# Five more fill products ahead of the first loads, and both cosine sums ahead of the weight scaling on GpSimd

**Profile.** The page is one execution under the profiler, slowest core; times in us unless marked ns, Lnnn a source line. Parts: engine busy times, 40 slices in busy tenths (PEclk is TensorE's granted clock), DMA queues, the critical chain, the costliest instruction groups (busy, mean ns, idle before and its releaser), DMA issues.

```text
span 110.5 us, 1884 instructions; the slowest of 8 cores (109.2 to 110.5 us)
## 1 busy us (share of the span) xinstructions
PE 101.7 (92%) x678; PEld 87.3 (79%) x678; DVE 81.2 (73%) x225; ACT 69.9 (63%) x146; POOL 22.2 (20%) x36
## 2 busy tenths in 40 slices
PE   5996999979899999899989999999999997999991
PEld 5993769879687998897867667777787795999990
DVE  5479887898999999898519939958776774483442
ACT  5003789486887999898056379684463915775740
POOL 7024008903398800000016200000000000200000
DMA  2999999999600000000000000000000000000000
GB/s 25 274 236 372 297 302 336 350 305 332 268 28 6 3 0 0 0 0 6 0 0 0 3 0 0 0 0 6 0 0 0 0 0 0 0 0 6 0 0 24
DMA packets 1704, 8.78 MB, mean 79 GB/s; under 512 B 192, under 2 KB 576, under 8 KB 1312
## 3 DMA queue, kind: packets, MB, share of 16 engines
q1 hardware_dynamic: 1552, 8.61, 24.8%
q10 hardware_dynamic: 144, 0.07, 0.3%
HBM read 8.61 MB, written 0.07 MB: 79 GB/s over the span
## 4 chain that ended last, share of the span: by engine, by line
PE 46%; DVE 31%; DMA 6%; ACT 5%; issue 5%; POOL 3%; SPq 1%; DVEq 0%; ACTq 0%
DVE amax L1034 7%; PE ps L617 7%; PE ps L625 6%; DMA ctxT<-ctxT_dram 6%; DVE max_cols L1122 4%; PE ps L524 3%; PE ps L525 3%; PE ps L526 3%; PE ps L533 3%; POOL xs L271 3%; PE ps L534 3%; PE ps L535 3%; DVE act L1055 2%; PE ps L316 2%; DVE act L1082 2%
## 5 line engine op out<-in xcount | busy, mean ns | idle before, releaser
L316 PE MATMUL ps<-ones 128*128 128x128 f32 x220 | 29.2, 293 | 1.3 <-POOL minus_half L243 1.3
L316 PEld LDWEIGHTS ps<-ones 128*128 128x128 f32 x220 | 28.3, 209 | 1.4 <-POOL minus_half L243 1.3
L839 ACT ACTIVATE E<-ps 128x512 f32<-128x512 f32 x16 | 9.7, 604 | 7.4 <-PE ps L526 6.7
L1131 DVE TENSOR_TENSOR P_lo<-E,P_hi 128x512 fp32r<-128x512 f32 x16 | 10.9, 689 | 4.1 <-ACT P_hi L841 3.9
L855 ACT ACTIVATE hid<-ps,small 128x128 f32<-128x128 f32 x32 | 9.1, 368 | 4.4 <-PE ps L617 4.4
L1122 DVE TENSOR_REDUCE max_cols<-ps 128x1 fp32r<-128x1024 f32 x8 | 9.4, 1217 | 2.8 <-PE ps L490 2.8
L617 PE MATMUL ps<-x4T,w 128*128 128x128 f32 x64 | 8.6, 278 | 0.4 <-DVE x4T L1181 0.4
L625 PE MATMUL ps<-w,hid 128*128 128x128 f32 x64 | 8.3, 275 | 0.0
L617 PEld LDWEIGHTS ps<-x4T,w 128*128 128x128 f32 x64 | 7.8, 192 | 0.6 <-DVE x4T L1181 0.6
L1034 DVE TENSOR_REDUCE amax<-ps 128x1 f32<-128x512 f32 x12 | 7.9, 688 | 0.0
L625 PEld LDWEIGHTS ps<-w,hid 128*128 128x128 f32 x64 | 7.7, 192 | 0.0
(11 more groups left out here) (211 smaller groups left out, 223.6 us busy)
## 6 DMA issues: line engine op xcount, KB each, us to landing
w<-w_dram SPq DMA_DIRECT2D x2, 2048.0 KB, 22.8
watt<-watt_dram SPq DMA_DIRECT2D x1, 1792.0 KB, 13.3
wf<-wf_dram SPq DMA_DIRECT2D x1, 576.0 KB, 7.8
xs<-x_dram SPq DMA_DIRECT2D x2, 256.0 KB, 5.8
b<-b_dram SPq DMA_DIRECT2D x1, 512.0 KB, 26.4
ctxT<-ctxT_dram SPq DMA_DIRECT2D x1, 384.0 KB, 7.1
ctx<-ctx_dram SPq DMA_DIRECT2D x1, 384.0 KB, 13.7
small<-small_dram SPq DMA_DIRECT2D x1, 88.0 KB, 13.4
```

The costliest lines, as they stand in the source:

```text
L316: mm(ps[:, bank, 0:P], ones[:, :], ones[:, :], start=True, stop=True)
L839: i = af(E[:, t, :], o, ACT.Exp, scale=SM_SCALE)
L1131: v.tensor_tensor(P_lo[:, t, :], E[:, t, :], P_hi[:, t, :].bitcast(fp32), ALU.subtract).then_inc(lo_dve, 1)
```

**Timings so far.**

| | us |
|---|---|
| time, median of 3 runs | 112.29 (111.94 to 112.58) |
| time of the profiled execution | 112.28 |
| its span on the slowest core, core 5 | 110.5 |
| spans of the other cores | 109.2 to 110.1 |
| busy on core 5: TensorE | 101.7 (92%) |
| busy on core 5: DVE | 81.2 (73%) |
| busy on core 5: ScalarE | 69.9 (63%) |
| busy on core 5: Pool | 22.2 (20%) |

**Task.**

```python
x = x + _L0_xattn_ref(_layernorm(x), ctx_768, ...)  # cosine of every token with every context row
x = x + _L0_ffn_ref(_layernorm(x), ...)             # quantised gated feed-forward
x = x + _L1_xattn_ref(_layernorm(x), ctx_768, ...)  # 8-head cross attention
x = x + _L1_ffn_ref(_layernorm(x), ...)             # mixture of 8 experts, top 2

def _L0_xattn_ref(visual_features, text_features, Wv, bv, Wt, bt):
    v = jnp.einsum('bsd,hd->bsh', visual_features, Wv) + bv
    t = jnp.einsum('bsd,hd->bsh', text_features, Wt) + bt
    dots = jnp.einsum('bih,bjh->bij', v, t)
    vn = jnp.linalg.norm(v, axis=-1)
    tn = jnp.linalg.norm(t, axis=-1)
    denom = jnp.maximum(vn[:, :, None] * tn[:, None, :], EPS)
    return dots / denom
def act_qdq(x):     # one scale for the whole tensor, over all tokens of all batch elements
    scale = jnp.maximum(jnp.max(jnp.abs(x)) / qmax, 1e-12)
    return jnp.clip(jnp.round(x / scale), -qmax - 1.0, qmax) * scale
```

**Change tried.** The fill products ahead of the first loads become 23, from 18. On Pool the sum of the second half of the cosines comes before the first scaling of weights, and the three scalings follow one another.

```diff
-        WARM = {"first loads": 18, "second layer norm": (4, 4), "token integers": 7, "up scale": 6,
+        WARM = {"first loads": 23, "second layer norm": (4, 4), "token integers": 7, "up scale": 6,
...
             add_cosines(0)
-            back_to_scale(0)
             add_cosines(1)
-            back_to_scale(1)
-            back_to_scale(2)
+            for w in range(3):
+                back_to_scale(w)
```

**Estimate beforehand.** The prediction took the first 26 us to be bound by work chained across engines, through the text product on TensorE. Fills, plus 0.6 to 0.7 us, and Pool's order, minus 0.1, gave near plus 0.55: 112.85 us, range 112.2 to 113.4.

**After the run.** Slower: a run takes 0.86% more time than it did.

The kernel became slower: 113.31 us (median of 10, 113.05 to 113.63) against 112.34 us (median of 10, 111.86 to 114.28). The ratio is 1.0086, 95% interval 1.0063 to 1.0110. The span of the slowest core in the profiled execution is 111.5 us, on core 5 again; the other cores lie between 110.8 and 111.3.

What follows compares the result with a forecast made beforehand.

Steps and rivals of the forecast that it cites:

- the term for Pool's order: Behind the second cosine half, summing before scaling weights was to save perhaps 0.1 us.
- Fills: Ahead of the text product on TensorE, five more fill products cost 1.2 to 1.3 us, delaying core 5 by 0.6 to 0.7.
- as was worked out for core 5: Fills end at about 9.5 us instead of 8.27, so the text product starts 0.6 to 0.7 us later than 8.84.
- 111.1 us: Where cores 5 and 2 were both to end after the longer fills; core 2's span was 0.4 us shorter before.
- the earlier sum: Pool's sum of the second cosine half starts some 0.35 us earlier when put ahead of scaling; perhaps 0.1 us is kept.
- the weights come later to TensorE: First weights scaled about 1 us later; their transposes and fills hold TensorE to about 23.5 us.

**Why the prediction had the direction, and missed a term.**

The kernel went from 112.34 to 113.31 us, +0.97 us, where 112.85 was forecast. The main cause, somewhat more than half, is the five extra fill products: with them alone the kernel took 112.94 us against 112.38, +0.56 us. The rest is the new order on Pool, which lengthened the way from the second cosine half to the first maximum from 7.78 to 8.17 us on every core, +0.39 us. Together that is 0.95 us. The split is no sharper than the interval of the first part, 0.54 to 1.05 us. The forecast fell 0.46 us short, and the term for Pool's order makes up for that: -0.1 us was forecast and +0.39 measured.

**Fills: right in what they do, and partly lucky in the size.** The prediction said that TensorE runs ten more matmul rows ahead of the text product, and that the text and everything behind it moves by what lies beyond the landing of the context: 0.6 to 0.7 us on the slowest core, 1.2 us on a core whose fills ended just as the text started. With the fills alone, the time rose by 0.56 us by the medians, and the mean span over all cores rose by 0.73 us (110.52 against 109.79). On the slowest core of the profiled execution, the text before the change waited 0.57 us for the context, so part of the fills fell into time that was idle anyway. That the delay goes through in full is shown by cutting each core's span at the starts of three instructions: 9.55 to 9.59 us from the text product to the second cosine half, and 84.2 to 84.5 us from the first maximum to the end, in all runs and on all cores. Another five fills added 1.26 us, with no idle time left to hide in.

The latest text product of the eight cores started at 9.46 us with the fills alone against 8.84 before, 0.62 us later, as was worked out for core 5. The cores it was worked out on did otherwise. On core 5 the fills were to end at 9.5 us; they ended at 8.12 us with the fills alone and at 9.21 us with the whole change. On core 2 the text was to start 1.2 us later; it started 0.74 and 0.63 us later. How long the fills take differs between the cores and from run to run (see the last section), so the hit on the slowest core is in part luck. The prediction's own numbers also do not meet at 111.1 us: core 2, at 110.1 us and 1.2 us later, would have ended at 111.3. The profile after the change by itself would have misled on core 5: there the text waited 0.27 us for a context that landed later in that execution, so its line names the load, not the fills.

**Pool's order: the step that failed.** The prediction took the earlier sum as a small gain, 0.1 us kept of 0.35, because the weights come later to TensorE and its transposes and fills would hold the tokens back. It was a loss of 0.39 us, and by another way. The sum came 0.29 us earlier, near the 0.35. The first scaling came 1.72 us later against the second cosine half (1.99 us behind its start instead of 0.27), not about 1 us. TensorE's fills behind the weights ended 5.1 us behind that start (23.09 and 1.06, less 19.03), which is where the prediction had them. But TensorE was not what held back: before it turned the tokens at 24.62 us it sat idle for 0.48 us, and the wait ended with DVE's normalise. The prediction asked what the later scaling does to those who read the weights, and not what else runs while Pool scales. This is what runs, in a window of the timeline after, core 5, from 22.7 to 23.4 us:

```profile
22.51 1.01 DVE L881 TENSOR_SCALAR xn<-xs,mv,rstd 128x128 f32<-128x128 f32 x1
22.60 0.83 POOL L267 TENSOR_TENSOR wf<-wf,wf_s 128x384 f32<-128x384 f32 x1
```

The first normalise begins at 22.51 us, while Pool is at its second scaling; Pool's third one follows from 22.60 to 23.43, and the normalise ends at 23.52, 0.09 us behind it. It took 1.01 us where the same instruction takes 0.34 with Pool idle. All that follows on DVE, the second half's reciprocal and the other normalises, moves with it. Before the change the last scaling was over at 22.29 us (21.46 and 0.83), and the normalise from 22.15 on took 0.35, so an overlap of 0.14 us with its end cost nothing.

Cause and not coincidence: with Pool's new order, 18 fills and the third scaling cut from 384 columns to 32, the first normalise took 0.43 us and ended 0.09 us behind Pool's short instruction (22.19 against 22.10), and the way from the second cosine half to the first maximum was 7.58 us. So the earlier sum gives 0.20 us (7.78 to 7.58), and the collision with the full third scaling takes 0.59 us (7.58 to 8.17): together the 0.39 us lost.

Not every Pool instruction does this. In the first layer norm of the same execution after the change, core 5, the same normalise of other tokens ran wholly beside an elementwise power on Pool, over 4 columns, and kept its 0.34 us:

```profile
7.78 1.01 POOL L252 TENSOR_TENSOR rstd<-mv,minus_half 128x4 f32<-128x4 f32 x1 [0.65 <-DVE mv L877]
8.09 0.34 DVE L881 TENSOR_SCALAR xn<-xs,mv,rstd 128x128 f32<-128x128 f32 x1
```

The Trainium skill, "SBUF — State Buffer", section "Who interferes with whom", says that a `tensor_scalar` of VectorE can, where its operands allow it, enter a mode that takes the SBUF ports it shares with GpSimd, and that then the one to issue second blocks until the other is through. The trace agrees that the normalise waits until Pool's scalings are through, 1.01 us against 0.34. The rule of the Trainium skill that who issues first gets the ports fits the second scaling, which began at 21.82, ahead of the normalise. It does not describe the third: the normalise began at 22.51, ahead of the third scaling at 22.60, and still ended behind it. Nor did the power, begun at 7.78, hold the normalise that began at 8.09. That it is the ports that block was not tried; the runs show that Pool's third scaling beside it is the cause.

**One measured number that does not decide.** With Pool's order alone the slowest core's time rose by 0.1 us only (112.48 against 112.38). Its interval (ratio 0.9991 to 1.0038, which is -0.10 to +0.43 us) holds both nothing and 0.39. The slowest of eight cores is set by where the text starts, and that was anywhere from 7.5 to 8.9 us on the cores of the profiled executions with 18 fills. The mean span over all cores and executions, 110.18 against 109.79 us, and the way from the second cosine half to the first maximum, read on each of the eight cores, show the 0.39. On top of the 23 fills the new order cost about the same: 0.37 us of time (113.31 less 112.94), 0.41 us of mean span (110.93 less 110.52).

**What to carry to other kernels.**

When an instruction is moved within one engine's program, list what the other engines run beside it in its new place, not only who reads its result: here 0.83 us of Pool's work that nothing on the chain was waiting for cost DVE 0.67 us on the chain. Here fill products ahead of a load were free only until the data had landed, which was a different moment on each of the eight cores; the core with the latest start set the time. Where a chain behind a wait is rigid, cut each core's span at the starts of two or three instructions: the pieces showed 0.39 us that the time of the slowest core did not settle.

**What the runs showed of the hardware that was not expected.**

The same 36 rows of fill took from 5.77 to 7.20 us on the cores of one execution before the change. Rows per stretch for cores 1 and 2 of that execution (stretch, its length, then TensorE's busy time and rows, its weight loads, the granted clock, the DMA share and GB/s):

```profile
3.20:5.20 2.00, 2.00 (x15) 2.00 (x15) 1.00 1.11 289
5.20:7.20 2.00, 1.83 (x17) 1.64 (x15) 1.00 0.90 203
```

```profile
3.20:5.20 2.00, 2.00 (x11) 2.00 (x11) 1.00 1.08 242
5.20:7.20 2.00, 2.00 (x12) 2.00 (x11) 1.00 0.94 247
```

Core 1 (first) is at 0.13 us a row where core 2 (second) is still at 0.18, although the profile has the granted clock at 1.00, the level of 2.4 GHz, in both. So 18 fills ended at moments that differ by 1.4 us between the cores of this execution. Which core is late changes from run to run: core 1 was the first to end them here, at 7.0 us, and the last, at 8.5 us, in the profile with 18 fills and the new order on Pool. What sets the moment at which the rows become shorter was not tried.

The normalise that began on DVE while Pool was at its second scaling did not get through when that one ended: Pool's third, begun 0.09 us after the normalise, ran in full first. Pool's own two overlapped by 0.05 us (the second ended at 22.65, the third began at 22.60). The power in the first layer norm did not hold the normalise at all, and DVE's statistics instructions took 0.28 us each beside the first scaling (21.02 to 21.85), as they did early in the kernel with Pool idle. What sets these apart from the normalise beside the third scaling was not tried.
